# An attention and feed-forward layer on eight cores: VectorE's small work is put in another order

**Profiler page.** One profiled execution on the slowest core, in us unless ns is written; L12 is line 12 of the kernel. 1 busy time (PEld: TensorE's weight loads), 2 busy tenths in 40 slices (PEclk: granted clock), 3 DMA queues, 4 the chain that ended last, 5 costly groups with the idle time before them and its releaser, 6 DMA issues.

```text
span 2542.0 us, 54001 instructions; the slowest of 8 cores (2518.3 to 2542.0 us)
## 1 busy us (share of the span) xinstructions
PE 2364.1 (93%) x17520; PEld 1640.3 (65%) x17520; DVE 1466.3 (58%) x2600; ACT 1147.1 (45%) x2202; POOL 561.8 (22%) x728
## 2 busy tenths in 40 slices
PE   3999999999999999999889999999999999999996
PEld 2888788878888788864434746546464564745544
DVE  3565555445554655536745656656565665656657
ACT  0223333233324332345655655555555565655555
POOL 1221122102120122100000604216051240603314
PEclk8999999999999999999989999999999999999998
DMA  9866754636542322063364444444444444444453
GB/s 165 171 161 139 152 110 109 124 95 156 142 114 84 117 82 101 36 249 117 116 199 84 84 84 83 84 83 76 91 76 85 82 81 89 76 89 80 84 98 133
DMA packets 42331, 278.46 MB, mean 110 GB/s; under 512 B 16688, under 2 KB 16688, under 8 KB 16720
## 3 DMA queue, kind: packets, MB, share of 16 engines
q0 software_dynamic: 19312, 159.66, 35.0%
q1 hardware_dynamic: 22176, 106.96, 12.1%
q10 hardware_dynamic: 576, 8.39, 0.9%
HBM read 389.42 MB, written 53.48 MB: 174 GB/s over the span
## 4 chain that ended last, share of the span: by engine, by line
PE 74%; DVE 8%; DMA 8%; issue 6%; ACT 3%; DVEq 0%; POOL 0%; ACTq 0%; SPq 0%; POOLq 0%
PE ps L611 67%; DMA x_s<-x 5%; DMA wv_s<-wv 2%; PE ps L898 2%; ACT ring L1374 1%; DVE sl L1931 1%; DVE praw L1938 1%; DVE x_s L1546 1%; DVE x_s L1540 1%; PE ps L727 1%; PE ps L742 1%; PE ps L722 1%; DMA ring<-wu 1%; DVE msT L1636 1%; PE ps L714 1%
## 5 line engine op out<-in xcount | busy, mean ns | idle before, releaser
L611 PE MATMUL ps<-ofm,ring 128*128 128x512 f16 x2048 | 474.9, 382 | 11.7 <-DVE praw L1938 6.5
L611 PE MATMUL ps<-x_s,wk_s 128*128 128x256 f16 x3584 | 431.6, 276 | 40.8 <-DMA x_s<-xs 25.7
L611 PE MATMUL ps<-wv_s,x_s 128*128 128x256 f16 x3584 | 436.1, 275 | 24.3 <-DVE wv_s L1513 9.9
L611 PEld LDWEIGHTS ps<-x_s,wk_s 128*128 128x128 f16 x3584 | 352.0, 99 | 91.7 <-issue 43.1
L1374 ACT ACTIVATE ring<-ring 128x1024 bf16<-128x1024 bf16 x384 | 398.6, 1048 | 6.2 <-DMA ring<-wu 6.2
L611 PEld LDWEIGHTS ps<-wv_s,x_s 128*128 128x128 f16 x3584 | 348.5, 99 | 79.2 <-issue 32.9
L611 PEld LDWEIGHTS ps<-ofm,ring 128*128 128x128 bf16 x2048 | 198.4, 98 | 261.4 <-issue 34.7
L611 PE MATMUL ps<-xqT,ring 128*128 128x512 f16 x1536 | 352.4, 379 | 1.4 <-ACT sl L1135 1.4
L611 PE MATMUL ps<-ring,praw 128*128 128x256 bf16 x2048 | 274.4, 274 | 33.0 <-DVE ring L1852 14.5
L1960 DVE SCALAR_TENSOR_TENSOR acc<-ps,acc 128x256 f32<-128x256 f32 x512 | 207.9, 421 | 130.1 <-PE ps L611 124.6
L611 PEld LDWEIGHTS ps<-xqT,ring 128*128 128x128 bf16 x1536 | 150.2, 98 | 182.8 <-issue 1.8
(11 more groups left out here) (156 smaller groups left out, 2839.2 us busy)
## 6 DMA issues: line engine op xcount, KB each, us to landing
x_s<-x SPq DMA_DIRECT2D x24, 2048.0 KB, 12.4
ring<-wg POOLq DMA_DIRECT2D x32, 1024.0 KB, 9.0
ring<-wu POOLq DMA_DIRECT2D x32, 1024.0 KB, 9.0
ring<-wd POOLq DMA_DIRECT2D x32, 1024.0 KB, 9.4
x_s<-xs POOLq DMA_DIRECT2D x8, 2048.0 KB, 19.6
x<-x_s SPq DMA_DIRECT2D x8, 2048.0 KB, 8.1
wk_s<-wk POOLq DMA_DIRECT2D x8, 1024.0 KB, 7.1
wv_s<-wv POOLq DMA_DIRECT2D x4, 2048.0 KB, 12.4
```

The source lines that it names most:

```text
L611: mm = e.matmul(PS[bank][:, 0:width], lt, rt, start=(first and dt == 0), stop=(last and dt == depth - 1), skip_group_check=True)
```

**Starting point.**

| what | before |
|---|---|
| time, median of 3 runs | 2546.68 us (2541.57 to 2554.36) |
| time of the profiled execution | 2543.88 us |
| its span, slowest of 8 cores | 2542.0 us |
| spans of the other cores | 2518.3 to 2535.2 us |
| TensorE (PE) busy | 2364.1 us, 93% |
| VectorE (DVE) busy | 1466.3 us, 58% |
| ScalarE (ACT) busy | 1147.1 us, 45% |
| GpSimd (POOL) busy | 561.8 us, 22% |
| mean granted TensorE clock, eight cores | 0.981 to 0.986 of full speed |
| granted clock in 1260 to 1280 us | 0.58 |
| PE busy in 1260 to 1280 us | 3.85 us of 20 |
| chain that ended last | PE 74%, DVE 8%, DMA 8%, issue 6%, ACT 3% |

**Task.**

```python
# x [2, 4096, 2048], 16 heads of 128, chunks of 64
q, k, v = proj(wq), proj(wk), proj(wv)
q = (q @ fq1_w.T + fq1_b) * (q @ fq2_w.T + fq2_b)
k = (k @ fk1_w.T + fk1_b) * (k @ fk2_w.T + fk2_b)
...
kv = shifted cumulative sum over chunks of k^T v
o = (q * scale) @ kv + tril((q * scale) @ k^T) @ v
o = o * rsqrt(mean(o * o) + 1e-5) * norm_w
x = layernorm(x + o @ wo.T)
...
xn = (x - mean) / sqrt(var + 1e-8)
s = 127 / max(|xn|)                     # one scale per row
xq = clip(round(s * xn), -128, 127) / s
p = silu(xq @ sign(W_g).T) * (xq @ sign(W_u).T)      # 8,192 columns
x = layernorm(x + p @ sign(W_d).T)
```

**Patch.** On VectorE, the masks of an attention pair's first scores come ahead of the block sums of x and wq; two block sums of wv come one feature step earlier; `ring_sum` 0 and 1 stand between the result blocks of gate and up units; the last row tile (L = 7) is centred, searched for its maximum, scaled and quantised in halves of 1,024 columns, and two of its four transposed quarters are copied by VectorE in place of ScalarE. On TensorE, a unit's product 1 waits for three signed parts of its weights and product 2 for the fourth, product 3 of an up unit waits for `m_ut` (the sum) and no longer for `m_c22` (the sum times the gate), the first down unit of the last part waits for the block sums of p one by one, and the output blocks (0, 3) and (1, 0) change places.

```diff
 def operands_landed(n):            # TensorE, ahead of product 1
...
                 if kind in "GU" or kind == "D" and key[2] == 0:
-                    e.wait_ge(*signed(use_of(n), 4))
+                    e.wait_ge(*signed(use_of(n), 3))
...
 def sums_ready(n, step):
+                if n == ND[7, 0, 0]:
+                    e.wait_ge(m_pt, 124 + step)
...
             def p3(n):
                 sums_ready(n, 3)
-                e.wait_ge(m_c22, n + 1)
+                if UNITS[n][0] == "U":
+                    q, k = UNITS[n][1]
+                    e.wait_ge(m_ut, 3 * (q * 4 + k) + 3)
+                else:
+                    e.wait_ge(m_c22, n + 1)
                 chain(n, 3, bank_x(n), False, True, m_x)
...
             def p2(n):
+                kind, key = UNITS[n]
+                if kind in "GU" or kind == "D" and key[2] == 0:
+                    e.wait_ge(*signed(use_of(n), 4))
...
 # TensorE, unit ND[7, 0, 0]
                     p3(n - 1)
+                    e.wait_ge(m_c21, n)
                     p2(n)
-                    e.wait_ge(m_pt, 16 * 8)
                     p7(n)
...
 # TensorE (VectorE's add_rows likewise)
+            output_block(1, 0)
+            features(m, 1)
             output_block(0, 3)
-            features(m, 1)
-            output_block(1, 0)
...
 # ScalarE: centre and scale_rows take a half
+            rows_out(6, 0)
+            rows_out(6, 1)
             root5(7)
-            centre(7)
+            centre(7, 0)
+            centre(7, 1)
+            rows_out(6, 2)
+            rows_out(6, 3)
             root8(7)
-            for b in range(4):
-                rows_out(6, b)
-            scale_rows(7)
-            for b in range(4):
-                rows_out(7, b)
+            scale_rows(7, 0)
+            scale_rows(7, 1)
+            rows_out(7, 0)
+            rows_out(7, 2)
             norm_rows(7)
...
 # VectorE, first stage
                     if s == 0 and g > 1:
-                        v_sums(g, (0,))
+                        v_sums(g, (0, 1))
                     with_features(NK[g, s, 1])
                     if s == 0:
-                        v_sums(g, (1, 2) if g > 1 else (0, 1, 2))
+                        v_sums(g, (2,) if g > 1 else (0, 1, 2))
...
+                    n = NV[g, s, 1]
+                    a = (g - 1) * 8 + 2 * s
+                    if g > 0 and s < 4:
+                        masks(a)
                     if 2 <= s < 6:
                         q_sums(g, (s - 2) // 2, (2 * (s % 2) + 1,))
                     if i >= 8:
                         x_sum(i + 1, 2)
-                    n = NV[g, s, 1]
                     if g > 0 and s < 4:
-                        a = (g - 1) * 8 + 2 * s
-                        masks(a)
                         masks(a + 1)
                         normalise(a)
...
 # VectorE, row_max(7): two halves and a maximum of both; quantise(7): two halves
+                    e.reduce_max(c[:, 8:9], u_v[3][:, 0:1024], axis=AX.X,
+                                 apply_absolute_value=True).then_inc(m_mh, 1)
+                    e.wait_ge(m_cen, 9)
+                    e.reduce_max(c[:, 9:10], u_v[3][:, 1024:2048], axis=AX.X,
+                                 apply_absolute_value=True).then_inc(m_mh, 1)
+                    e.wait_ge(m_mh, 2)
+                    e.tensor_tensor(c[:, 8:9], c[:, 8:9], c[:, 9:10], op=ALU.max).then_inc(m_mx, 1)
...
             mean_var(7)
             deviation(7)
+            xq_sums(2, (0,))
             row_max(7)
-            for i in range(4):
-                ring_sum(0, i)
+            xq_sums(2, (1, 2))
             quantise(7)
+            rows_out(1)
+            xq_sums(2, (3,))
+            rows_out(3)
             xq_sums(3)
+            ring_sum(0, 3)
...
 # VectorE, gate and up units
                     gate_block(n, 1, 0).then_inc(m_c11, 1)
+                    ring_sum(v, 0)
...
                     gate_block(n, 2, 2).then_inc(m_c21, 1)
+                    ring_sum(v, 1)
...
                     gate_block(n, 0, 1).then_inc(m_c22, 1)
-                    ring_sum(v, 0)
-                    ring_sum(v, 1)
                     ring_sum(v, 2)
```

More of the change, by code:

```diff
@@ L290, in build_nc @@
         m_qv = sem("m_qv")
+        m_qw = sem("m_qw")
+        m_mh = sem("m_mh")
         m_xqt = sem("m_xqt")
@@ L351, in state_bank @@
             return 6 if s < 6 else 6 + (t + (g == 3 and s == 7)) % 2
+        OB = [(L, o) for L in range(8) for o in range(4)]
+        OB[3], OB[4] = OB[4], OB[3]
+        OI = {b: i for i, b in enumerate(OB)}
         def xq_place(L):
@@ L558, in _ @@
             e.wait_ge(m_yst[1], 64)
-            e.wait_ge(m_xq, 8)
+            e.wait_ge(m_xq, 9)
             e.wait_ge(m_qt, 32)
@@ L632, in operands_landed @@
                     e.wait_ge(m_xqt, 12)
-                    e.wait_ge(m_qv, 32)
+                    e.wait_ge(m_qv, 30)
+                    e.wait_ge(m_qw, 2)
                 if kind in "GU" or kind == "D" and key[2] == 0:
-                    e.wait_ge(*signed(use_of(n), 4))
+                    e.wait_ge(*signed(use_of(n), 3))
             def sums_ready(n, step):
@@ L809, in turn_rows @@
                 bank = 6 + b % 2
-                e.wait_ge(m_xq, L + 1)
+                e.wait_ge(m_xq, L + 1 + (L == 7 and b >= 2))
                 e.wait_ge(*free[bank])
@@ L816, in turn_rows @@
                 mm.then_inc(m_qt, 1)
-                free[bank] = (m_qv, 4 * L + b + 1)
+                free[bank] = (m_qw, b // 2 + 1) if L == 7 and b % 2 else (m_qv, 4 * L + (b if L < 7 else b // 2) + 1)
             def plain(n):
@@ L878, in output_block @@
             def output_block(L, o):
-                i = 4 * L + o
+                i = OI[L, o]
                 bank = i % 6
@@ L1036, in _ @@
             output_block(3, 2)
+            output_block(3, 3)
             turn_outputs(30)
             turn_outputs(31)
-            output_block(3, 3)
+            output_block(4, 0)
             turn_rows(1, 0)
             turn_rows(1, 1)
-            output_block(4, 0)
+            output_block(4, 1)
             turn_rows(1, 2)
             turn_rows(1, 3)
-            output_block(4, 1)
+            output_block(4, 2)
             turn_rows(2, 0)
             turn_rows(2, 1)
-            output_block(4, 2)
+            output_block(4, 3)
             turn_rows(2, 2)
             turn_rows(2, 3)
-            output_block(4, 3)
             for L in range(5, 8):
@@ L1230, in rows_out @@
                 if b == 0:
-                    e.wait_ge(m_op, 4 * L + 4)
+                    e.wait_ge(m_op, OI[L, 3] + 1)
                 e.activation(ofm[:, L % 2, 4 * b:4 * b + 4, (L // 2) * 128:(L // 2 + 1) * 128],
@@ L1343, in root8, with centre @@
                 e.activation(lnc[:, L % 2, 6:7], lnc[:, L % 2, 5:6], AF.Sqrt, bias=eps8).then_inc(m_sd[L % 2], 1)
-            def centre(L):
-                u = u_v[L % 4]
+            def centre(L, half=None):
+                cols = slice(0, 2048) if half is None else slice(half * 1024, half * 1024 + 1024)
+                u = u_v[L % 4][:, cols]
                 e.activation(u, u, AF.Identity, bias=lnc[:, L % 2, 2:3]).then_inc(m_cen, 1)
             def norm_rows(L):
-                e.wait_ge(m_cen, L + 1)
+                e.wait_ge(m_cen, L + 1 + (L == 7))
                 e.wait_ge(m_mv[L % 2], 6 * (L // 2) + 3)
@@ L1356, in norm_rows, with scale_rows @@
                 e.activation(ystage[L % 2][:, :], u_v[L % 4], AF.Identity, scale=lnc[:, L % 2, 4:5]).then_inc(m_yy, 1)
-            def scale_rows(L):
+            def scale_rows(L, half=None):
                 e.wait_ge(m_mx, 4 * L + 3)
@@ L1362, in scale_rows @@
                     e.wait_ge(m_yy, L + 1)
-                e.activation(u_v[1 if L == 7 else L % 4], u_v[L % 4], AF.Identity, bias=magic,
+                cols = slice(0, 2048) if half is None else slice(half * 1024, half * 1024 + 1024)
+                e.activation(u_v[1 if L == 7 else L % 4][:, cols], u_v[L % 4][:, cols], AF.Identity, bias=magic,
                              scale=lnc[:, L % 2, 10:11]).then_inc(m_tq, 1)
@@ L1416, in _ @@
             outputs_out(31)
+            root5(3)
             rows_out(1, 0)
             rows_out(1, 1)
-            root5(3)
+            centre(3)
             rows_out(1, 2)
             rows_out(1, 3)
-            centre(3)
             root8(3)
@@ L1518, in left_sums, with right_sums @@
                     e.tensor_tensor(b(6), b(1), b(5), op=ALU.subtract).then_inc(signal, 1)
[L1520 to L1526, removed]
+            def right_sums(b, signal, done, steps=(0, 1, 2, 3)):
+                if 0 in steps:
+                    e.tensor_tensor(b(3), b(2), b(3), op=ALU.subtract).then_inc(signal, 1)
+                if 1 in steps:
+                    e.wait_ge(signal, done + 1)
+                    e.tensor_tensor(b(5), b(3), b(0), op=ALU.add).then_inc(signal, 1)
+                if 2 in steps:
+                    e.wait_ge(signal, done + 2)
```

(59 more changed lines are left out.)

**Effect.** The kernel now needs 3.0% less time.

| | before | after |
|---|---|---|
| median | 2549.48 us | 2473.88 us |
| time of the profiled execution | 2543.88 us | 2473.87 us |
| spans of the eight cores | 2518.3 to 2542.0 us | 2455.0 to 2472.0 us |
| mean granted TensorE clock of the cores | 0.981 to 0.986 | 0.985 to 0.987 |

The ratio is 0.9703, with a 95% interval from 0.9669 to 0.9737: the kernel is 3% faster. The medians are of four runs each.

The account below looks back on a forecast made before the run. The prediction took TensorE, busy for 93% of the span, as the bound, so its idle time counts. Terms of 8, 3, 12, 9, 4 and 3.5 us sum to 39.5; less about a quarter, 30 us: 2516 us, range 2502 to 2537.

Parts of the forecast that it names:

- masks ahead of the block sums: Score outputs' 18.2 us of waits for masked scores mostly go, some V-result waits grow: 8 us less.
- block sums of wv one step earlier: Waits for block sums of wv lose one step in two groups: 3 us less of 9.9.
- weight block sums, and an up unit's last product on the sum: First down unit after a gate unit: 12 us of 14.5; up unit's product 3 skips the multiplication: 4 of 6.5.
- product 1 on three signed parts: 30 waits for signs at a unit's product 1: 9 us less of 13.7, the rest returning at the next wait.
- last row tile in halves, two copies on VectorE: Between last output block and first gate unit, halves overlap the chain's steps; new sums take a little back: 3.5 us less.
- a quarter off for waits uncovered: Taken off the 39.5 us sum of all terms, since a removed wait often uncovers the next: 30 us less expected.
- sentence on the other side: VectorE's masks and early sums delay results, about a microsecond in most of 88 units: about 2575 us; slower by over 0.5%: 0.03.

**Why the prediction was right in its direction and wrong in its size.**

Forecast were 2516 us and a range of 2502 to 2537; measured were 2473.88 against 2549.48 us. The forecast took TensorE's idle time as the only thing that counts and named the waits that would shorten. That held: the number of matmuls is the same, and the stages became shorter by 19.5, 5.2 and 41.5 us, 66 us in the mean of eight cores. Faster by over 0.5% had a chance of 0.84.

The main cause of the measured outcome is that TensorE stopped less for VectorE and ScalarE, and that most of the removed waits stayed removed. In the third stage TensorE's idle gaps fell from 48.6 to 15.0 us and from 98 to 36 in number, and the stage from 1242.1 to 1200.6 us. Two things did it, each measured without the other. The wait for signs, moved from product 1 to product 2 for the fourth part, gave 16.3 us alone. The weight block sums between the result blocks gave 21.8 us together with the release of an up unit's last product by the sum. The 3.4 us that remain of the stage were not isolated; that is little more than the 2.1 us by which the stage moved in a run that leaves it alone. The third thing is in the first stage: the masks ahead of the block sums gave 16.2 us alone.

Term by term (us less; measured in the mean of eight cores):

| term | forecast | measured |
|---|---|---|
| masks ahead of the block sums | 8 | 16.2, alone |
| block sums of wv one step earlier | 3 | not isolated; 3.3 is left of the first stage, whose time moves by more; its waits for these sums fell from 9.9 to 6.4 |
| weight block sums, and an up unit's last product on the sum | 12 + 4 | 21.8, together |
| product 1 on three signed parts | 9 | 16.3, alone |
| last row tile in halves, two copies on VectorE | 3.5 | 5.2 for the whole second stage |
| a quarter off for waits uncovered | -9.5 | nothing beside the terms above, which hold what came back |

**The step that failed is the sizing of the terms, by discounts.** Each wait had already been cut by a guess at what would return (masks from 18.2 to 8, signs from 13.7 to 9), and a quarter was then taken off the sum. With the masks alone ahead, the masked-score waits fell by 14.9 us in the mean of eight cores and the waits for V results rose by 2.4, and the first stage was 16.2 us shorter. With the signs alone, no other wait in the slowest core's list grew by more than 0.5 us, and the third stage was 16.3 us shorter. No row of the profile had been given for the second discount.

**A wait costs more than its listed idle time.** The forecast priced waits by the list. A 512-column matmul is counted busy for 0.379 us while the next starts 0.216 us after it, so each stop hides 0.163 us in "busy". In the third stage 62 fewer waits hide about 10 us, and idle time fell by 33.6 us; the two together are 43.7, against 41.5 measured. Counted by the starts of the matmuls, in the mean of eight cores, the stops lost 66.5 us before and 26.6 after, and matmuls at half clock 6.7 and 4.2: 42.4 us less. The hidden part is also one reason why the busy time of the same matmuls fell by 20 us in the page; fewer matmuls at half clock (52 and 32 in the third stage), which count as busy for longer, are another. For the signs it mattered most: 29 stops with 13.4 us listed lost 18.1 on one core, and the stage without them took 16.3 us less.

**The block sums and the up product are no separate terms.** The forecast added 12 and 4 us. With the block sums alone the kernel did not become faster at all (ratio 1.0024): they took away seven waits of 2.1 us, but stood on VectorE ahead of each up unit's last sum, and 31 short waits became 0.69 us longer, which gave 21 us back. With the up product alone the third stage was only 2.1 us shorter, and would have been about 7 at the clock of the kernel before. Together they gave 21.8. In the whole change the up product was worth 28.5 us (1229.1 less 1200.6). The forecast had the mechanism of this loss in its sentence on the other side, VectorE's early sums holding back results that are needed sooner, at about a microsecond in most units. What keeps it from happening is the edit that it had counted as a 4 us item.

**The last row tile** was sized about right, and what it did is read from the traces alone. From the last output-block matmul to the first gate matmul 20.5 us passed on the slowest core before, and 17.8 after. Most of the gap is still there: the quantisation waits for one scale over the whole row, and PE stands for 7.6 us until the first half is there. The other half of the 5.2 us lies ahead of the last output block. There the waits for attention outputs being normalised fell from 4.6 to 0.9 us and the one for the weights wo (2.4) went away, while 2.6 us of waits for quantised rows came and those for masked scores grew from 1.1 to 2.8. Besides the exchange of two output blocks, the transposes of several row tiles come one output block later there; no run separates these.

**What to carry to other kernels.**

Price a removed wait by the starts of the instructions on the bounding engine and not by the list of idle time: on TensorE here each stop cost its listed idle time and 0.16 us more, and stops shorter than that were not listed, so many short stops are underrated most. When work is moved ahead on a helper engine, look at what then stands behind it there and who waits for that; here an edit that takes one 0.69 us operation out of the wait decides whether the move gains 22 us or nothing. And discount a term by a wait that the trace shows behind it, not the sum once more out of habit.

**What the runs showed of the hardware.**

Waits of about 2 us let TensorE's clock fall, but not each time. In the kernel before, one of the seven 2.08 us waits was followed by 10 slow matmuls on core 0, and two on core 1, with 11 slow matmuls each; with the up product alone there were four on core 0. Over eight cores with seven waits each, such falls followed 9 of 56 waits in the kernel before, 17 with the masks alone, 19 with the signs alone and 34 with the up product alone, all within 9 matmuls of the wait. In the four traces with the block sums moved no such wait was left, and on none of their cores was a matmul slow between the first 6 us of the stage and its last 75. A slow 256-column matmul took 0.421 us where the others took 0.272, and the next started about 0.1 us later than the cadence; a slow 512-column one took 0.634 in place of 0.379, and the next started 0.21 later. Each fall cost 1.6 to 1.7 us more than the wait itself. The Trainium skill, "TensorE: Matmul & The Clock Gate", section "HAM oscillation — how this bites in real kernels", describes falls of the clock that waits for data bring about; here the waits ahead of them, of 2.08 us, are for VectorE.
